# Half-precision rotated biases, one C product per group made by VectorE, and another order of work between chunks, in a state-space mixer

**Trace summary.** The page is one execution under the profiler, slowest core; times in us unless marked ns, Lnnn a source line. Parts: engine busy times, 40 slices in busy tenths (PEclk is TensorE's granted clock), DMA queues, the critical chain, the costliest instruction groups (busy, mean ns, idle before and its releaser), DMA issues.

```text
span 5075.3 us, 124318 instructions
## 1 busy us (share of the span) xinstructions
PE 4842.7 (95%) x44960; PEld 3098.9 (61%) x44960; DVE 3812.8 (75%) x6810; ACT 3199.5 (63%) x7688; POOL 1431.7 (28%) x1163
## 2 busy tenths in 40 slices
PE   1999999999999999999999999999999999999999
PEld 0566666666666666666666666666666666666665
DVE  6777777777777777777777777777777777777775
ACT  2666666666666666666666666666666666656664
POOL 2222233222233222233222332222332222322223
PEclk9999999999999999999999999999999999999999
DMA  3000000000000000000000000000000000000000
GB/s 91 14 26 26 26 11 16 26 26 26 26 10 18 26 26 26 22 7 24 26 26 26 9 18 26 26 26 26 10 18 26 26 26 14 14 26 26 26 18 14
DMA packets 56821, 117.51 MB, mean 23 GB/s; under 512 B 5027, under 2 KB 5283, under 8 KB 55715
## 3 DMA queue, kind: packets, MB, share of 16 engines
q1 hardware_dynamic: 56422, 111.10, 6.6%
HBM read 77.52 MB, written 33.55 MB: 22 GB/s over the span
## 4 chain that ended last, share of the span: by engine, by line
PE 69%; DVE 16%; issue 7%; ACT 6%; DMA 1%; SPq 0%; DVEq 0%; ACTq 0%
PE bank L1002 23%; PE bank L1045 10%; PE bank L1125 6%; PE bank L1065 5%; PE bank L1073 5%; PE bank L1028 4%; PE bank L1176 4%; PE bank L1080 3%; PE bank L1189 2%; PE bank L1190 2%; PE bank L1094 2%; DVE bshare L976 2%; DVE arena L766 2%; DVE arena L750 1%; ACT arena_r L490 1%
## 5 line engine op out<-in xcount | busy, mean ns | idle before, releaser
L451 ACT ACTIVATE arena<-bank,gw 128x128 f32<-128x128 f32 x4096 | 1114.2, 383 | 660.1 <-PE bank L1028 659.3
L400 POOL TENSOR_TENSOR state<-state,dec 128x256 f32<-128x256 f32 x256 | 166.8, 652 | 2734.5 <-PE bank L1073 2734.5
L1002 PE MATMUL bank<-x_hi,w_hi 128*128 128x512 f16 x2304 | 882.6, 383 | 13.1 <-issue 8.6
L1002 PE MATMUL bank<-x_hi,w_lo 128*128 128x512 f16 x2304 | 875.6, 380 | 1.3 <-issue 1.3
L1002 PE MATMUL bank<-x_lo,w_hi 128*128 128x512 f16 x2304 | 875.8, 380 | 0.0
L766 DVE TENSOR_TENSOR arena<-bank,arena 128x512 f32<-128x512 f32 x1024 | 657.0, 683 | 108.8 <-PE bank L1045 108.8
L740 DVE TENSOR_TENSOR arena<-bank,cshare 128x512 f32<-128x512 f32 x512 | 353.9, 691 | 429.4 <-PE bank L1125 429.4
L1045 PE MATMUL bank<-arena 64*128 64x128 f32 x8192 | 594.9, 285 | 0.0
L1125 PE MATMUL bank<-trig_r,rot_r 98*128 98x512 f32 x1024 | 540.5, 533 | 32.5 <-ACT feat_t L637 23.6
L1045 PEld LDWEIGHTS bank<-arena 64*128 64x128 f32 x8192 | 496.9, 187 | 96.6 <-issue 64.2
L740 DVE TENSOR_TENSOR arena<-bank,bshare 128x512 f32<-128x512 f32 x512 | 353.6, 691 | 227.5 <-PE bank L1125 159.7
(11 more groups left out here) (165 smaller groups left out, 8704.4 us busy)
## 6 DMA issues: line engine op xcount, KB each, us to landing
xn<-in_u_dram SPq DMA_DIRECT2D x32, 1024.0 KB, 5.6
res<-in_u_dram SPq DMA_DIRECT2D x128, 256.0 KB, 3.0
out_dram<-res SPq DMA_DIRECT2D x128, 256.0 KB, 2.0
arena<-in_w_in_dram SPq DMA_DIRECT2D x4, 1216.0 KB, 9.1
wo<-in_w_out_dram SPq DMA_DIRECT2D x1, 2048.0 KB
rot<-in_mh_bias_dram SPq DMA_DIRECT2D x6, 256.0 KB
mh<-in_mh_bias_dram SPq DMA_DIRECT2D x1, 512.0 KB
bout_bc<-in_bout_dram SPq DMA_DIRECT2D x1, 256.0 KB
```

What stands on the lines that cost most here:

```text
L451: e = nc.scalar.activation(decay[:, i, j, b, q, :], dbank[j][:, (2 * q + b) * T:(2 * q + b + 1) * T], ACT.Exp, bias=gw[:, 2 * i + b, h:h + 1])
L1002: m = mm(bank[:, :], w[:, k, c0:c0 + P], x[:, k, :], start=(k == 0 and i == 0), stop=(k == KD - 1 and i == 2))
```

**Starting point.**

| | before |
|---|---|
| time, median of 3 | 5072.57 us (5072.39 to 5073.87) |
| the profiled execution's own time | 5077.08 us |
| its span | 5075.3 us |
| granted TensorE clock | 0.997 |
| PE busy | 4842.7 us (95%) |
| VectorE (DVE) busy | 3812.8 us (75%) |
| ScalarE (ACT) busy | 3199.5 us (63%) |
| GpSimd (POOL) busy | 1431.7 us (28%) |
| chain that ended last, by engine | PE 69%, DVE 16%, issue 7%, ACT 6% |

**Reference program.**

```python
xn = layernorm(x)
z, x, B_raw, C_raw, dd_dt, dd_A, trap_raw, angles = split(xn @ W_in.T)
Bm = rms(B_raw) * Bn_w + B_bias        # the bias is one row of 64 per head
Cm = rms(C_raw) * Cn_w + C_bias
Bm, Cm = rot(Bm, angles), rot(Cm, angles)   # first 32 of 64 columns are turned by cos, sin
A, dt, trap = min(-softplus(dd_A), -1e-4), softplus(dd_dt + dt_bias), sigmoid(trap_raw)
g = 1 - 0.5 * trap
h_t = (g * exp(A * dt) + 0.5 * trap) * h_(t-1) + x_t (outer) (g * dt * Bm)   # step by step
y_t = h_t . Cm + D * x_t
attn = (y * silu(z)) @ W_out.T
s = xn @ Win + bin_
ffn = (sum_j relu(s * W1_j + b1_j) * W2_j + b2) @ Wout + bout
return x + attn + ffn
```

**Patch.** The bias rows and the table of sines and cosines become f16 (the bias is scaled by a power of two in the prologue, and `head` undoes that scale). C of the second pair of each group is no longer rotated on TensorE: VectorE makes it in two operations from tables of cosines and sines, which now have memory of their own (`cosx`, `sinx`), with one column of bias each. Between chunks ScalarE squares the raw B and C earlier and rounds `acc` later, VectorE's first `combine` of the last group comes after its second `scores`, and the last product of `out_low` runs over 128 rows in place of 64. The loading and rounding of the bias rows moves behind the weights' in the prologue.

```diff
-        rot, rot_r = sb_both("rot", [P, 2, NH, DS])
-        trig_r = sb("trig_r", [P, TOK], F32R)
+        rot = sb("rot", [P, 2, NH, DS], F16)
+        trig = sb("trig_h", [P, TOK], F16)
...
-        cosx, sinx = ecum[:, 1, :], gate[:, 0, :]
+        cosx, sinx = sb("cosx", [P, TOK]), sb("sinx", [P, TOK])
...
@@ ScalarE, main @@
-                    else:
-                        high_acc(it)
@@ ScalarE, tail @@
                     high_y(it, range(NG // 2))
                     if not pre:
                         high_y(it, range(NG // 2, NG))
+                        high_acc(it)
...
                 nc.scalar.activation(lg, xb, ACT.Abs).then_inc(soft.sem, 1)
+                act.wait_ge(bc_mm.sem, bc_mm.at(n, 1))
+                act.wait_ge(ysum_ok.sem, ysum_ok.at(it, NG))
+                act.wait_ge(share.sem, share.at(n - 1, 5))
+                nc.scalar.activation(rms_a[:, :], gp0[:, :], ACT.Square, scale=ds_col).then_inc(sq_ok.sem, 1)
                 act.wait_ge(soft.sem, soft.at(n, 1))
                 nc.scalar.activation(lg, lg, ACT.Exp, scale=-1.0).then_inc(soft.sem, 1)
                 act.wait_ge(soft.sem, soft.at(n, 2))
                 nc.scalar.activation(lg, lg, ACT.Ln, bias=1.0).then_inc(soft.sem, 1)
 
-                act.wait_ge(bc_mm.sem, bc_mm.at(n, 1))
-                act.wait_ge(ysum_ok.sem, ysum_ok.at(it, NG))
-                act.wait_ge(share.sem, share.at(n - 1, 5))
-                nc.scalar.activation(rms_a[:, :], gp0[:, :], ACT.Square, scale=ds_col).then_inc(sq_ok.sem, 1)
                 if outs:
                     high_y(it, range(NG // 2, NG))
+                    high_acc(it)
@@ VectorE, head @@
+                into = dst[:, g % 2, q, :]
...
+                if q == 1 and which == 1:
+                    nc.vector.scalar_tensor_tensor(out=into, in0=cosx[:, :], scalar=col("cA", g), in1=base[:, :],
+                                                   op0=ALU.mult, op1=ALU.add).then_inc(table_ok.sem, 1)
+                    dve.wait_ge(table_ok.sem, table_ok.at(it, g + 1))
+                    nc.vector.scalar_tensor_tensor(out=into, in0=sinx[:, :], scalar=col("cB", g), in1=into,
+                                                   op0=ALU.mult, op1=ALU.add).then_inc(head_ok.sem, 1)
+                    return
+                bank = head_bank(g, q, which)
-                nc.vector.tensor_tensor(dst[:, g % 2, q, :], bank[:, :], base[:, :], ALU.add).then_inc(head_ok.sem, 1)
+                nc.vector.scalar_tensor_tensor(out=into, in0=bank[:, :], scalar=bias_down, in1=base[:, :],
+                                               op0=ALU.mult, op1=ALU.add).then_inc(head_ok.sem, 1)
@@ VectorE, main @@
-                    combine(it, g, 0)
                     if g + 1 < NG:
+                        combine(it, g, 0)
                         for j in hidden_units(g):
                             hidden(it, j)
                         head(it, g + 1, 1, 0)
                     scores(it, 2 * g + 2)
+                    if g + 1 == NG:
+                        combine(it, g, 0)
@@ TensorE, rotate @@
-                mm(head_bank(g, q, which)[:, :], rot_r[0:NR, which, 2 * pair:2 * pair + 2, :].rearrange("p j n -> p (j n)"),
-                   trig_r[0:NR, :], start=True, stop=True).then_inc(rot_mm.sem, 1)
+                mm(head_bank(g, q, which)[:, :], rot[0:NR, which, 2 * pair:2 * pair + 2, :].rearrange("p j n -> p (j n)"),
+                   trig[0:NR, :], start=True, stop=True).then_inc(rot_mm.sem, 1)
@@ TensorE, main @@
                         spread_cum(it, g + 1)
-                        rotate(it, g + 1, 1, 1)
@@ TensorE, out_low @@
-                mm(bank[:, :], acc_r[r, h, cols], wf_r[r, :], start=False, stop=True).then_inc(out_mm.sem, 1)
+                mm(bank[:, :], acc_r[:, h, cols], wf_r[:, :], start=False, stop=True).then_inc(out_mm.sem, 1)
@@ TensorE, tail @@
                 rotate(n, 0, 1, 0)
-                rotate(n, 0, 1, 1)
```

More of the change, by code:

```diff
@@ L50 @@
 A_LEAST = 1e-18
+BIAS_EXP = 10
 STAIR, RISE = 13, 38
@@ L55 @@
 for _name, _n in (("normw", 1), ("dtbias", 1), ("phase", 1), ("onerow", 1), ("eps", 1), ("bin", 1), ("b2", 1),
-                  ("W1", INNER), ("b1", INNER), ("W2", INNER), ("D", NG), ("part", 2)):
+                  ("W1", INNER), ("b1", INNER), ("W2", INNER), ("D", NG), ("part", 2), ("cA", NG), ("cB", NG)):
     PC[_name] = (sum(n for _, n in PC.values()), _n)
@@ L147, in mixer @@
         cst = sb("cst", [P, N_KEEP])
-        sel_r = sb("sel_r", [P, 2, P], F32R)
+        sel_h = sb("sel_h", [P, 2, P], F16)
         pc = sb("pc", [P, N_PCOLS])
@@ L157, in mixer @@
         ones = sb("ones", [NH, T])
-        scales = sb("scales", [P, 16])
+        scales = sb("scales", [P, 22])
         xn = sb("xn", [P, NB, DM])
@@ L235, in mixer @@
         hi_done, lo_done, mh_done = sem("hi_done"), sem("lo_done"), sem("mh_done")
-        rot_masked, rot_rounded, rot_part, rot_done = sem("rot_masked"), sem("rot_rounded"), sem("rot_part"), sem("rot_done")
+        rot_masked, rot_max, rot_allmax, rot_scaled = sem("rot_masked"), sem("rot_max"), sem("rot_allmax"), sem("rot_scaled")
+        rot_rounded, rot_part, rot_done = sem("rot_rounded"), sem("rot_part"), sem("rot_done")
         wo_hi_done, wo_lo_done = sem("wo_hi_done"), sem("wo_lo_done")
@@ L255, in mixer @@
         sig_ok, gate_ok = count("sig_ok", 3 * NG), count("gate_ok", NG)
-        rot_mm, head_ok = count("rot_mm", 4 * NG), count("head_ok", 4 * NG)
+        rot_mm, head_ok, table_ok = count("rot_mm", 3 * NG), count("head_ok", 4 * NG), count("table_ok", NG)
         diff_mm, cb_mm, exp_ok, s_mul = count("diff_mm", 2 * NG), count("cb_mm", 2 * NG), count("exp_ok", 2 * NG), count("s_mul", 2 * NG)
@@ L285, in mixer @@
         stage = [arena[:, k * WCOLS:(k + 1) * WCOLS] for k in range(KD)]
-        rot_tmp = arena_r[:, 0:2 * NH * DS]
+        rot_raw = arena[0:NR, 0:2 * NH * DS]
+        rot_hi = arena[0:NR, 2 * NH * DS:4 * NH * DS]
+        rot_of = rot[0:NR].rearrange("p w h n -> p (w h n)")
+        bias_up, bias_down, bias_part = scales[:, 19:20], scales[:, 20:21], scales[:, 21:22]
         block = ctx.enter_context(nc.Block())
@@ L302, in _ @@
             sp.dma_start(mh[0:DS, :, :], mh_bias[1:2, 0].broadcast_to([DS, NH, DS])).then_inc(loaded, 16)
[L303 to L307, removed]
             sp.dma_start(wo[:, :, :], w_out.rearrange("(k p) n -> p k n", p=P)).then_inc(loaded, 16)
@@ L336, in tail @@
                     load_u(1)
+                    sp.wait_ge(lo_done, KD)
+                    into = rot_raw.rearrange("p (w h n) -> p w h n", w=2, h=NH)
+                    for copy in range(3):
+                        for swapped in range(2):
+                            r = 2 * ROPE * copy + ROPE * swapped
+                            sp.dma_start(into[r:r + ROPE], mh_bias[swapped:swapped + 1].broadcast_to([ROPE, 2, NH, DS])).then_inc(rot_in, 16)
+                    sp.dma_start(into[96:NR], mh_bias[1:2].broadcast_to([NR - 96, 2, NH, DS])).then_inc(rot_in, 16)
                     return
@@ L365, in _ @@
                                     ALU.add).then_inc(mh_done, 1)
[L368 to L371, removed]
             pool.wait_ge(wo_hi_done, 2)
@@ L411, in tail @@
                     pool.wait_ge(st_zero, 1)
+                    pool.wait_ge(rot_in, 16 * 7)
+                    by_head = rot_raw.rearrange("p (h n) -> p h n", n=DS)
+                    nc.gpsimd.tensor_tensor(by_head, by_head, const("rmask", slice(0, NR)).unsqueeze(1).broadcast_to([NR, 2 * NH, DS]),
+                                            ALU.mult).then_inc(rot_masked, 1)
+                    pool.wait_ge(rot_max, 2)
+                    nc.gpsimd.partition_all_reduce(scales[:, 17:18], scales[:, 16:17], P, RMAX).then_inc(rot_allmax, 1)
                 else:
@@ L428, in _ @@
             nc.scalar.activation(wf_hi[:, :], wf[:, :], ACT.Copy).then_inc(wo_hi_done, 1)
-            act.wait_ge(rot_masked, 1)
-            act.wait_ge(lo_done, KD)
-            nc.scalar.activation(rot_tmp[0:NR, :], rot[0:NR].rearrange("p w h n -> p (w h n)"), ACT.Copy).then_inc(rot_rounded, 1)
             def norm(n):
@@ L568, in tail @@
                 act.wait_ge(sin_ok.sem, sin_ok.at(n, 1))
-                act.wait_ge(rot_mm.sem, rot_mm.at(it, 4 * NG))
-                nc.scalar.activation(trig_r[DS:DS + 2 * ROPE, :], feat[DS:DS + 2 * ROPE, :], ACT.Copy).then_inc(trig_hi.sem, 1)
-                nc.scalar.activation(trig_r[0:2 * ROPE, :], feat[DS:DS + 2 * ROPE, :], ACT.Copy).then_inc(trig_hi.sem, 1)
+                act.wait_ge(rot_mm.sem, rot_mm.at(it, 3 * NG))
+                nc.scalar.activation(trig[DS:DS + 2 * ROPE, :], feat[DS:DS + 2 * ROPE, :], ACT.Copy).then_inc(trig_hi.sem, 1)
+                nc.scalar.activation(trig[0:2 * ROPE, :], feat[DS:DS + 2 * ROPE, :], ACT.Copy).then_inc(trig_hi.sem, 1)
                 nc.scalar.activation(tr2, cA[64:96, :], ACT.Exp, scale=scales[64:96, 1:2]).then_inc(trap_e.sem, 1)
@@ L597, in tail @@
```

(73 more changed lines are left out.)

**Forecast.** TensorE alone was taken to bound the groups, at about 14.25 us each, ScalarE and VectorE the part between chunks. +39 us and -56 us sum to -17 us, with a little more for earlier releases: 5048 us, range 4985 to 5095.

**After the run.** The edit cost 1.3% of the run time.

| | before | after |
|---|---|---|
| time, median | 5073.22 us | 5138.66 us (5135.81 to 5143.49) |
| ratio, 95% interval | | 1.013 (1.0112 to 1.0147): slower by about 65 us |
| span of the profiled execution | 5075.3 us | 5138.3 us |
| granted TensorE clock | 0.997 | 0.978 |

The account below looks back on a forecast made before the run.

Parts of the forecast that it names:

- a loss of 1.2 us a chunk in the groups: All groups of a chunk, VectorE's longer work against TensorE's saving: about +1.2 us a chunk, +39 us in all.
- two that keep 0.3: Two groups of a chunk were to keep TensorE's whole saving of 0.3 us.
- the group that normalises: The group already bound by VectorE was to lose 0.9 us.
- VectorE's stretch: From the add to the gate's end: grows by about 0.95 us against 0.7 us of slack, so TensorE waits about 0.5 us.
- The four groups with statistics: Groups with input statistics: TensorE waits about 0.5 us at the gate, turning the gain into a loss of 0.2 us.
- The saving on TensorE: In each group: one rotation less (0.24 us) and 0.02 us on each of three others, 0.30 us.
- Between chunks: Square some 2 us earlier, VectorE's queue lets through about 1.5; with one rotation less 1.75 us a chunk, -56 us.
- The prologue: Before the first chunk: a few us either way.

**Why the prediction was wrong.**

The forecast was 5048 us, faster by about 25 us, from a loss of 1.2 us a chunk in the groups and a gain of 1.75 us between chunks. Measured were 5138.66 us against 5073.22 us, slower by 65 us. Two of its sums were off by a little: the terms of the loss (four groups at 0.2, one at 0.9, two that keep 0.3) make 1.1 us, and two VectorE operations of 0.74 us in place of one of 0.69, with 0.05 us on another, make 0.84 us more in a group and not 0.95. Neither explains the miss.

**The main cause.** The kernel is slower because C of each second pair became two dependent VectorE operations, for whose result TensorE then waits, and because its clock falls behind the longest of these waits. With that alone undone, and everything else of the change kept, it took 5015.82 us: the two operations cost 123 us and the rest of the change gave 58 us. With C of the seventh group alone back on TensorE it took 5046.71 us, so that one group of eight gives back 92 us, three quarters of the cost: 67 us in its own step and 25 us at the start of the next chunk.

**The step that failed: the group that normalises (the seventh, in which VectorE also normalises the next input) was put at +0.9 us a chunk; it took +2.79 us** (14.54 to 17.33 us between the first `outputs` of the sixth and of the seventh group). The sum took a wait as the time that it lasts, and left out the clock behind it. The 2.79 us are 1.69 us of clock, 0.57 us of longer waiting by the pair (17.33 less the clock and less the 15.07 us that the step takes with C back on TensorE) and 0.53 us that stay with C back (15.07 - 14.54).

- *The clock, 1.69 us.* TensorE waited 1.47 us at the gate and 0.22 us at the next rotation, and behind that its granted clock was 0.65 over the next 4.9 us: the twelve products of the x projection took 4.28 us in place of 2.59. It was tested by filling the idle stretch: with 16 products done twice the wait was 0.58 us, the clock stayed at 1.00, the step took 15.65 us, and the kernel took 5086.65 us, 52 us less; 29 slow sets at 1.69 us, one in nearly every chunk, are 49 us. The Trainium skill (TensorE: Matmul & The Clock Gate, Part 1: The HAM clock gate) says that the array runs at 1.2 or 2.4 GHz and that the low level is the default, which activity releases; the trace agrees, with products 0.43 and 0.22 us apart. The kernel before had no such sets of twelve: in that step TensorE waited 0.23 us, once, and the clock was 1.00.
- *VectorE's stretch, 1.10 us of waiting.* From the add that makes B of the second pair to the gate's end in that group it grew from 6.77 to 8.01 us, by 1.24 us and not 0.95. With C back on TensorE it was 7.43 us: 0.58 us are the pair's, and 0.66 us come with the rest of the change. Most of the latter lies in the operations of the normalisation, from the first to the gate: 2.36 us before, 2.98 us with C back, 2.77 us in the changed kernel. They run beside GpSimd's work, and in the rows below the slow ones are those beside its fade of the state.

VectorE and GpSimd in that stretch (start us, us, operation, [idle before]), in the changed kernel and then with C back on TensorE:

```profile
2102.60 0.75 DVE L750 SCALAR_TENSOR_TENSOR arena<-sinx,pc,arena 128x512 f32<-128x512 f32 x1
2102.87 0.96 POOL L402 TENSOR_TENSOR state<-state,dec 128x256 f32<-128x256 f32 x1 [7.92 <-PE bank L1104]
2103.26 0.59 DVE L719 TENSOR_TENSOR nt<-nt 128x4 f32<-128x4 f32 x1
...
2103.89 0.63 DVE L721 SCALAR_TENSOR_TENSOR nt<-mv,pc,nt 128x4 f32<-128x4 f32 x1
```

```profile
2056.22 0.63 POOL L402 TENSOR_TENSOR state<-state,dec 128x256 f32<-128x256 f32 x1 [7.96 <-PE bank L1097]
2056.26 0.61 DVE L726 TENSOR_TENSOR nt<-nt 128x4 f32<-128x4 f32 x1
```

In the changed kernel the first two operations on four columns took 0.59 and 0.63 us; before, where the fade lay later, their medians were 0.152 and 0.223 us. With C back on TensorE these two are at their old times, and the fourth, which starts beside the fade, takes 0.61 us in place of 0.16. The fade slowed as well: a mean of 903 ns in the changed kernel, and 659 ns with C back.

The Trainium skill (SBUF — State Buffer, Who interferes with whom) says that a VectorE instruction with two SBUF inputs contends with a GpSimd instruction that reads SBUF, and that the order of issue decides which of them blocks. The two operations of the pair read tables in SBUF where the add read a bank, and the trace agrees as far as these rows go: the fade that starts beside the second of them takes 0.96 us, against 0.63. The share of the 123 us that is due to it was not measured by itself.

**The four groups with statistics: right in mechanism, and half the size.** The forecast was a wait of about 0.5 us at the gate and a net loss of 0.2 us a group. The wait was 0.45 us and the net loss 0.09 us (57.34 - 56.98, over four). The saving on TensorE was under-sized: with all four rotations of a group kept on TensorE in f16 a group took 14.05 us against 14.25, so that 0.2 us were saved there where four f16 rotations at 0.02 us make 0.08.

**Between chunks: over-sized, since the pair and TensorE's clock took part of the gain back.** The forecast was -1.75 us a chunk. With C back on TensorE the stretch from the seventh group to the copy of `feat_t` (the mark of a chunk's start) was 1.40 us shorter than before, and the next one, to `to_heads` of the second group, 0.29 us shorter in the chunk looked at (21.77 against 22.06): with the clock at its full level the new order gave about what was expected. In the changed kernel the two were -0.70 and +0.35 us. Averaged over the kernel, the first chunk's start left out, they make -1.18 us with C back and -0.55 us in the changed kernel. In the new order TensorE comes early to a result of the VectorE and ScalarE steps and waits just ahead of `feat_t`: 1.14 to 1.16 us with C back and 1.16 to 2.15 us in the changed kernel, against 0.38 us at most before. Behind that the clock often fell. TensorE's timeline, first before, then in the changed kernel:

```profile
2145.60 2.03 PE L1197 MATMUL bank<-wo_hi,arena_r 128*128 128x512 f32 x8
```

```profile
2167.50 0.53 PE L1288 MATMUL bank<-cst,feat 97*128 97x97 f32 x4 [1.51 <-ACT feat L640]
...
2169.23 0.39 PE L1151 MATMUL bank<-trig_h,rot 98*128 98x512 f16 x1 [0.77 <-ACT feat_t L645]
2169.27 3.43 PE L1222 MATMUL bank<-wo_hi,arena_r 128*128 128x512 f32 x8
```

```profile
2168.50:2173.00 4.50, 3.77 (x11) 2.89 (x11) 3.29 (x5) 3.31 (x11) 0.00 (x0) 0.65 0.00 0
```

Eight products took 3.43 us here, at a granted clock of 0.65, and 2.03 us before. Over the 31 chunks they took 3.3 to 3.8 us in 30 of the changed kernel and 2.2 us in one; with C back on TensorE they were slow in 17, with the 16 products repeated in 12, with C of the seventh group alone back in 5, and before in one. In the changed kernel the stretch is 22.3 us where they are slow and 21.27 us where they are not, so that this place costs about 32 us there (30 times 1.07, an estimate from these rows). With C back it is 1.08 us longer where they are slow, about 18 us over 17 chunks, so that part of this cost belongs to the new order and not to the pair.

**The prologue** gave 15.7 us where "a few us either way" were forecast: the first `feat_t` came at 122.0 us in place of 137.7 us. About 3 us of it go again in the first chunk, whose stretch to the second group took 25.7 us in place of 22.5. With C back on TensorE the first mark came at 123.5 us, so that the later loading and rounding of the biases, or something else in the prologue, gives it and not the pair; which part does was not tried.

**What to carry to other kernels.**

Moving 0.24 us of work from the engine that sets the pace to one that is 75% busy can lose time, if that engine's result is awaited within the same group: read from the timeline the slack between its result and the wait for it, stage by stage (0.7 us here, for a stretch that grew by 0.84 us in a group with statistics), and look first at the stage where the other engine already ends the wait. A wait on TensorE is not priced by its length alone: one of 1.47 us cost 1.69 us more behind it, by the clock. Where such a wait can't be removed, work that fills it may pay: 16 repeated products a chunk made this kernel 52 us faster than it was without them. Removing the wait paid more: 123 us with C back on TensorE.

**What the runs showed of the hardware that was not expected.**

- An idle stretch of 1.47 us, another of 0.22 us 0.66 us later, and TensorE's granted clock fell: 4.0 to 4.3 us for twelve products in 29 sets, with a mean clock of 0.978 over the kernel. With 0.58 us in place of 1.47 us it did not.
- The length of the waits does not settle it alone. At the start of a chunk, with C back on TensorE, waits alike to 0.02 us (1.14 to 1.16 us, then 0.77 us) were followed by eight products in 3.3 to 3.8 us in 17 of 31 chunks and in 2.2 us in the other 14.
- VectorE operations on four columns took 0.59 to 0.63 us beside GpSimd's fade, against 0.15 to 0.22 us without it.
